# A graph layer with mixture of experts: weight conversion inside the first expert steps, adding scatters in place of a combining stage

## The edit

Each weight tile is now a "unit" (16 in all). Units 0 to 3 are loaded into space of `k.w2` that is not yet in use, and units 4 to 15 into the space of `k.acc`, three at a time, after `acc` has been copied to a DRAM tensor `sums`. Seven units are loaded in the routing, and the rest in the expert steps, at least one step being set aside for each expert. All low parts are made by VectorE. VectorE also multiplies the results with their shares, which are gathered from DRAM. GpSimd scatters the results with an add onto `sums`, each scatter waiting for the one before, and `sums` is copied to the output.

```diff
+UNITS, AHEAD, SPARE_RAW, HEAD = 2 * EXP, 4, 3, 9
+def raw_of(k, u):
+    if u < AHEAD:
+        return k.raw[u]
+    at = (u - AHEAD) % SPARE_RAW * (KT * HID)
+    return k.acc[:].rearrange("p t d -> p (t d)")[:, at:at + KT * HID]
+def fetch(k, a, sp, u):
+    if u >= AHEAD + SPARE_RAW:
+        sp.wait_ge(k.s_lo, u - SPARE_RAW + 1)
...
+def high(nc, k, act, u):
+    act.wait_ge(*raw_sem(k, u))
+    nc.scalar.copy(weight_of(k, u, 0), raw_of(k, u)).then_inc(k.s_hi, 1)
+def low(nc, k, dve, u):
+    dve.wait_ge(k.s_hi, u + 1)
+    nc.vector.tensor_tensor(weight_of(k, u, 1), raw_of(k, u), weight_of(k, u, 0), ALU.subtract).then_inc(k.s_lo, 1)
...
 (feed_forward: up and down of step i)
+        if ready is not None:
+            ready(pe, i, 0)
...
 (route, sync)
-            for e in range(2, EXP):
-                load(e, e % 2)
+            sp.dma_start(k.sums[0:NP, :].rearrange("(t p) d -> p t d", p=P), k.acc[:]).then_inc(s_init, 16)
...
+            for u in range(AHEAD, AHEAD + SPARE_RAW):
+                fetch(k, a, sp, u)
 (route, gpsimd)
-            for e in range(EXP):
-                pool.wait_ge(s_hi2, e + 1)
-                nc.gpsimd.tensor_tensor(k.w2[:, e, 1], raw2[e % 2][:], k.w2[:, e, 0], ALU.subtract).then_inc(s_lo2, 1)
+            pool.wait_ge(s_lists, 1)
+            load_rows(nc, k, 0)
 (route, vector)
-            link(nc.vector.tensor_scalar(per_e[:, 0, :], incl[:, TILES - 1, :], float(MP - 1), None, ALU.add))
+            link(nc.vector.tensor_scalar(per_e[:, 0, :], incl[:, TILES - 1, :], 1.0, float(MP - 1), ALU.max, ALU.add))
-            low1(3)
-            for e in range(4, EXP):
-                low1(e)
 (experts)
+        def ready(pe, i, second):
+            if isinstance(i, int) and i < EXP:
+                pe.wait_ge(k.s_lo, 2 * i + 1 + second)
             def store(i):
-                pool.wait_ge(f.s_y, i + 1)
+                pool.wait_ge(s_y2, i + 1)
+                if i >= 1:
+                    pool.wait_ge(s_store[(i - 1) % 2], 16 * WIDE * ((i - 1) // 2 + 1))
...
-                    nc.gpsimd.indirect_dma_start(k.slots, bass.IndirectOffsetOnAxis(ap=k.slot_i[:, n:n + 1], axis=0),
-                                                 y[:, i % 2, w, :], None).then_inc(s_store[i % 2], 16)
+                    nc.gpsimd.indirect_dma_start(k.sums, bass.IndirectOffsetOnAxis(ap=k.dest_i[:, n:n + 1], axis=0),
+                                                 y[:, i % 2, w, :], None, compute_op=ALU.add).then_inc(s_store[i % 2], 16)
...
+            sp.dma_start(a.out[0:FULL * P, :].rearrange("(p t) d -> p (t d)", p=P),
+                         k.sums[0:FULL * P, :].rearrange("(p t) d -> p (t d)", p=P)).then_inc(s_out, 16)
...
+            def at_step(i):
+                if i == 0:
+                    high(nc, k, act, AHEAD + SPARE_RAW)
+                elif AHEAD + SPARE_RAW + 2 * i < UNITS:
+                    high(nc, k, act, AHEAD + SPARE_RAW + 2 * i - 1)
+                    high(nc, k, act, AHEAD + SPARE_RAW + 2 * i)
...
+                nc.vector.tensor_tensor(y[:, par], y[:, par], part[:, bass.ds(i * WIDE, WIDE)].unsqueeze(2).to_broadcast(
+                    [P, WIDE, D]), ALU.mult).then_inc(s_y2, 1)
+            def aside(i, half):
+                if i == 0:
+                    low(nc, k, dve, AHEAD + SPARE_RAW - 1 + half)
+                elif AHEAD + SPARE_RAW + 2 * i < UNITS:
+                    low(nc, k, dve, AHEAD + SPARE_RAW + 2 * i - 1 + half)
+            for u in range(AHEAD, AHEAD + SPARE_RAW - 1):
+                low(nc, k, dve, u)
...
-def combine(nc, k, a):
-    parts = [range(0, 1), range(1, 3), range(3, 7), range(7, 15), range(15, TILES)]
...
-        combine(nc, k, a)
```

More of the change, by code:

```diff
@@ L135, in row_on_all, with weight_of, raw_sem, load_rows @@
     return v.rearrange("(a d) -> a d", a=1).to_broadcast([P, v.shape[0]])
+def raw_of(k, u):
[3 more added lines that the diff above has]
+    return k.acc[:].rearrange("p t d -> p (t d)")[:, at:at + KT * HID]
+def weight_of(k, u, part):
+    e, second = divmod(u, 2)
+    whole = k.w2[:, e, part].rearrange("p b d -> p (b d)") if second else k.w1[:, e, part].rearrange("p k b m -> p (k b m)")
+    return whole
+def raw_sem(k, u):
+    return (k.s_raw[u], 16) if u < AHEAD else (k.s_raw[(u - AHEAD) % SPARE_RAW], 32 + 16 * ((u - AHEAD) // SPARE_RAW))
+def fetch(k, a, sp, u):
+    e, second = divmod(u, 2)
+    if u >= AHEAD + SPARE_RAW:
+        sp.wait_ge(k.s_lo, u - SPARE_RAW + 1)
+    if second:
+        sp.dma_start(raw_of(k, u).rearrange("p (b d) -> p b d", b=HB), a.e_W2[e].rearrange("(b p) d -> p b d", p=P)).then_inc(
+            raw_sem(k, u)[0], 16)
+    else:
+        sp.dma_start(raw_of(k, u).rearrange("p (k h) -> p k h", k=KT), a.e_W1[e].rearrange("(k p) h -> p k h", p=P)).then_inc(
+            raw_sem(k, u)[0], 16)
+def high(nc, k, act, u):
[4 more added lines that the diff above has]
+    nc.vector.tensor_tensor(weight_of(k, u, 1), raw_of(k, u), weight_of(k, u, 0), ALU.subtract).then_inc(k.s_lo, 1)
+def load_rows(nc, k, i):
+    for w in range(WIDE):
+        n = i * WIDE + w
+        nc.gpsimd.indirect_dma_start(k.xin[:, i % 2, w, :], None, k.tokens, bass.IndirectOffsetOnAxis(
+            ap=k.token_i[:, n:n + 1], axis=0)).then_inc(k.s_load[i % 2], 16)
 def setup(nc, k, a):
@@ L1035, in _, with feed_forward @@
             sums(ITEMS - 1)
-def feed_forward(nc, sb, ps, sem, n, width, name, gelu, weights, b1, xin, landed, gain, words=None):
+def feed_forward(nc, sb, ps, sem, n, width, name, gelu, weights, b1, xin, landed, gain, words=None, head=3, ready=None):
     f = Names()
@@ L1086, in down @@
         pe.wait_ge(s_h, i * 2 + 2)
+        if ready is not None:
+            ready(pe, i, 1)
         steps = [(hx, w2, b) for b in range(HB) for hx, w2 in ((hh, w.w2h), (hh, w.w2l), (hl, w.w2h))]
@@ L1107, in pe_program @@
         up(pe, 0, 0, weights(pe, word(pe, 0))[OWN])
-        steps(1, 1, 2)
-        with pe.Fori(1, (n - 2) // 2) as m:
+        for i in range(1, head, 2):
+            steps(i, 1, 2)
+        with pe.Fori((head - 1) // 2, (n - 2) // 2) as m:
             steps(m * 2 + 1, 1, 2)
@@ L1133, in step @@
                 nc.scalar.copy(hh[:, par, q * half:(q + 1) * half], hf[:, q]).then_inc(s_hhi, 1)
-        for i in range(3 if words is not None else n):
+        for i in range(head if words is not None else n):
             step(i, i % 2)
         if words is not None:
-            by_pairs(act, 3, n, step)
+            by_pairs(act, head, n, step)
     def split_x(dve, i, par, w, which=NEXT):
@@ L1159, in split_h, with dve_program @@
                                     ALU.subtract).then_inc(s_h, 1)
-    def dve_program(dve, before, leave):
+    def dve_program(dve, before, leave, aside=None):
         def step(i, par, ahead=True):
@@ L1167, in step @@
             split_x(dve, i + 1, 1 - par, w)
+            if aside is not None:
+                aside(i, 0)
             split_h(dve, i, par)
+            if aside is not None:
+                aside(i, 1)
             leave(i - 1, 1 - par, w, LAST)
@@ L1175, in dve_program @@
         before(2, 0)
+        if aside is not None:
+            aside(0, 0)
         split_h(dve, 0, 0)
-        for i in range(1, 3 if words is not None else n - 2):
+        if aside is not None:
+            aside(0, 1)
+        for i in range(1, head if words is not None else n - 2):
             step(i, i % 2)
         if words is not None:
-            by_pairs(dve, 3, n - 2, step)
+            by_pairs(dve, head, n - 2, step)
         step(n - 2, n % 2, ahead=False)
@@ L1375, in sem @@
             return own.enter_context(nc.semaphore(name))
-        raw1 = [sb(f"r_raw1{i}", [P, KT, HID]) for i in range(2)]
-        raw2 = [sb(f"r_raw2{i}", [P, HB, D]) for i in range(2)]
+        k.raw = [k.w2[:, EXP - AHEAD + u].rearrange("p n b d -> p (n b d)").bitcast(F32) for u in range(AHEAD)]
         wr = sb("wr", [P, KT, EXP])
@@ L1422, in route @@
         s_flags, s_inv = sem("r_flags"), sem("r_inv")
+        s_share = sem("r_share")
         s_kept = sem("r_kept")
-        s_raw1 = [sem(f"r_s_raw1{i}") for i in range(2)]
-        s_raw2 = [sem(f"r_s_raw2{i}") for i in range(2)]
         s_const, s_cols = sem("r_const"), sem("r_cols")
-        s_hi1, s_hi2, s_lo1, s_lo2 = (sem(n) for n in ("r_hi1", "r_hi2", "r_lo1", "r_lo2"))
+        s_init, s_lists = sem("r_init"), sem("r_lists")
         @block.sync
@@ L1437, in _ @@
                 sp.dma_start(rows_c[lo:lo + EXP * KT, :], v.rearrange("e (k p) -> (e k) p", p=P)).then_inc(s_const, 16)
[L1439 to L1446, removed]
+            for u in range(AHEAD):
+                fetch(k, a, sp, u)
             for c in range(TILES // CHUNK):
@@ L1450, in _ @@
                              xn[:, c * CHUNK:(c + 1) * CHUNK, :]).then_inc(s_kept, 16)
-            for e in range(2, EXP):
-                load(e, e % 2)
+            sp.dma_start(k.sums[0:NP, :].rearrange("(t p) d -> p t d", p=P), k.acc[:]).then_inc(s_init, 16)
```

(142 more changed lines are left out.)

## What the kernel has to compute

```python
logits = xt @ Wr + br
probs = softmax(logits); top_p, top_idx = top_k(probs, 2)
weights = top_p / top_p.sum(axis=-1, keepdims=True)
xn = (xt - mu) * rsqrt(var + LN_EPS)
xe = xn[None] * ln_g[:, None, :] + ln_b[:, None, :]
h = gelu(einsum('end,edh->enh', xe, W1) + b1)      # 256 -> 1024
y = einsum('enh,ehd->end', h, W2) + b2             # 1024 -> 256
out = (weights[:, :, None] * take(y, top_idx)).sum(axis=1)
return x + out
```

## Where the time went without the edit

| What | Measured |
|---|---|
| median of 3 runs | 1293.91 us (1290.12 to 1295.8) |
| the profiled execution: its own time, its span | 1295.54 us, 1293.7 us |
| busy: PE, DVE, ACT, POOL | 983.0, 837.9, 666.6, 582.6 us |
| one weight tile of 1 MB: cast on ACT, subtraction on DVE, on POOL | 1.90, 2.29, 4.06 us |
| issue to landing, median: weight tile of 1 MB, `e_b` of 1 MB, scattered rows | 7.7, 5.2, 2.4 us |
| DVE in the routing: a 128x200 operation alone; the three longest small ones | 0.37 us; 4.10, 4.23, 4.07 us |

### Profiler output for the unedited kernel

One profiled execution on the slowest core, in us unless ns is written; L12 is line 12 of the kernel. 1 busy time (PEld: TensorE's weight loads), 2 busy tenths in 40 slices (PEclk: granted clock), 3 DMA queues, 4 the chain that ended last, 5 costly groups with the idle time before them and its releaser, 6 DMA issues. The chain is left out here.

```text
span 1293.7 us, 30374 instructions
## 1 busy us (share of the span) xinstructions
PE 983.0 (76%) x8471; PEld 840.1 (65%) x8472; DVE 837.9 (65%) x1813; ACT 666.6 (52%) x1826; POOL 582.6 (45%) x595
## 2 busy tenths in 40 slices
PE   4638888887777588774799978113999999999950
PEld 3427777776556466553788978002999988999940
DVE  5647876767777577878798873973544444444426
ACT  4537677765767565653566645222544444444410
POOL 2067777777777667775500002315233333333210
PEclk9859999998989888997899985555999999999985
DMA  5445655555556656550000019143111111111127
GB/s 161 136 135 157 163 153 158 157 153 149 151 142 164 177 140 194 162 158 6 2 0 0 0 44 321 65 158 105 39 49 49 49 49 49 49 49 49 33 79 248
DMA packets 76626, 139.15 MB, mean 108 GB/s; under 512 B 14200, under 2 KB 44612, under 8 KB 76392
## 3 DMA queue, kind: packets, MB, share of 16 engines
q0 software_dynamic: 24960, 69.80, 19.7%
q1 hardware_dynamic: 45634, 62.31, 15.4%
q10 hardware_dynamic: 5926, 5.83, 1.4%
HBM read 119.31 MB, written 18.58 MB: 107 GB/s over the span
## 5 line engine op out<-in xcount | busy, mean ns | idle before, releaser
L641 POOL DMA_INDIRECT rows<-table,src_i x384 | 371.0, 966 | 139.3 <-issue 109.7
L953 PE MATMUL ps_sum<-wx,sel 128*128 128x264 f32 x976 | 268.4, 422 | 74.3 <-DVE wx L711 73.9
L953 PEld LDWEIGHTS ps_sum<-wx,sel 128*128 128x128 f32 x976 | 189.0, 204 | 121.0 <-DVE wx L711 90.9
L834 ACT ACTIVATE sel<-iota_n,dst_e 128x128 f32 x488 | 155.7, 392 | 184.0 <-PE ps_sum L953 163.9
L1128 ACT ACTIVATE e_hf<-e_ps_h,e_b 128x256 f32<-128x256 f32 x256 | 100.1, 473 | 170.3 <-PE e_ps_h L1080 170.3
L711 DVE TENSOR_TENSOR wx<-rows,ps_am 128x1024 f32<-128x1024 f32 x122 | 148.5, 1217 | 40.4 <-ACT ps_am L843 37.9
L1090 PE MATMUL e_ps_y<-w,e_hh 128*128 x1024 | 169.4, 273 | 0.0
L1080 PE MATMUL e_ps_h<-e_xh,w 128*128 128x256 bf16 x1024 | 160.2, 274 | 0.5 <-ACT e_hf L1128 0.5
L1731 POOL DMA_INDIRECT slots<-e_y,slot_i x64 | 63.5, 992 | 210.8 <-DVE e_y L1767 201.0
L1158 DVE TENSOR_TENSOR e_hl<-e_hf,e_hh 128x1024 bf16<-128x1024 f32 x64 | 78.4, 1225 | 115.0 <-ACT e_hh L1133 115.0
L1090 PE MATMUL e_ps_y<-w,e_hl 128*128 x512 | 139.6, 273 | 0.0
(11 more groups left out here) (342 smaller groups left out, 1883.6 us busy)
## 6 DMA issues: line engine op xcount, KB each, us to landing
dst_all<-dst_f SPq DMA_DIRECT2D x98, 256.0 KB
r_raw<-in_L_ffn_W_dram SPq DMA_DIRECT2D x16, 1024.0 KB, 7.7
rows<-table,src_i POOLq DMA_INDIRECT x392
tokens<-w SPq DMA_DIRECT2D x5, 640.0 KB, 10.1
out_dram<-acc ACTq DMA_DIRECT2D x24, 128.0 KB
table<-agg SPq DMA_DIRECT2D x4, 660.0 KB, 4.2
acc<-in_x_dram SPq DMA_DIRECT2D x4, 640.0 KB, 9.0
got<-slots SPq DMA_DIRECT2D x2, 1280.0 KB, 15.8
```

Of the source, the lines that this page charges most:

```text
L641: nc.gpsimd.indirect_dma_start(rows[:, slot, j, :], None, k.table, bass.IndirectOffsetOnAxis(ap=k.src_i[:, j, g:g + 1], axis=0)).then_inc( ...
L834: m = nc.scalar.activation(sel[:, i % RING, j, :], k.iota_n[:, bass.ds(b * P, P)], ACT.Abs, scale=-1.0, bias=k.dst_e[:, j, bass.ds(g, 1)])
L953: m = nc.tensor.matmul(ps_sum[i % 2][:], sel[:, s, j, :], wx[:, s, j, :], start=(j == 0), stop=(j == JG - 1))
```

## Timing with the edit

The kernel now needs 4.4% less time.

The changed kernel takes 1236.96 us (median of 4 runs, 1234.09 to 1240.83), beside 1294.86 us for the kernel before (1290.12 to 1296.53): a ratio of 0.956, 95% interval 0.9522 to 0.9599. The profiled execution took 1235.46 us, with a span of 1233.7 us.

The account below looks back on a forecast made before the run. TensorE was taken as full through 32 expert steps of about 10.97 us, with gains before and after them. Start, converting steps and end summed as 1293.9 - 42 + 6 - 21 = 1237 us, between 1221 and 1266.

Parts of the forecast that it names:

- The lists: Lists of rows made by VectorE before the expert steps: ready near 842 instead of 855.87, without GpSimd's subtractions beside them.
- The first expert matmul: Start of the expert steps: first matmul near 854, 42 us earlier, with two weight subtractions half hidden by the gather.
- The first steps: Steps 0 to 4, converting nine units: VectorE about 10.6 of 10.97 us, fetches waiting for subtractions, 6 us charged.
- The end: After the last expert matmul: adding scatter and copy, about 26 us instead of 47, gaining 21.
- Add, multiply, issue and landing: At the kernel's end, ahead of the copy: these may take 9 us together.
- The copy: Final copy of 3.2 MB at the end: 17 us, at the 5.2 us that one load of 1 MB took.
- The forecast's way to a slower kernel: Expert steps: scatters wait for each other; a 13 us pair loses 65 us, ending near 1302; slower by over 0.5%: 0.10.

## Review

### Why the total came out as predicted, and which step missed

The main cause of the 57.9 us is that stretches in which TensorE mostly stood still became shorter: the end by 26.0 us, the stretch from the lists of rows to the first expert matmul by 20.3, and that from the normalization of the rows to the lists by 12.5. The reading and combining at the end gave way to one copy: from the last matmul to the end it took 47.0 us before and 21.0 after, and with this part kept and the conversion put back as before the kernel took 1272.3 us instead of 1293.74. The conversion of the expert weights no longer stands between the lists and the first expert matmul: with the conversion put in the routing, behind the lists, all on VectorE, and all else as changed, the kernel took 1263.86 us instead of 1236.96, and the first matmul stood 28.1 us later. And the lists came earlier because GpSimd no longer subtracts weights beside VectorE's small operations.

**The lists: forecast 13.9 us earlier, measured 12.5.** The forecast was that GpSimd's weight subtractions held up three small operations of VectorE, for 11.5 us in all, and that one subtraction of VectorE, of 2.29 us, would go as well. The three took 4.10, 4.23 and 4.07 us before, and 0.37, 0.37 and 0.19 after. With three such GpSimd subtractions added to the changed kernel, on tiles that nothing else reads, VectorE lost 11.2 us again (one run). The small rest is a wait of 1.41 us for TensorE that the removed subtraction had covered.

**The first expert matmul: forecast 42 us earlier, measured 32.9 (counted from the normalization of the rows). This is the step that failed.** It put 12 us between the lists and the first matmul, with two weight subtractions on VectorE "half hidden by the gather". They were not hidden: they held up the gather itself. GpSimd's issue of the second step's rows took 5.31 us instead of 0.95, the rows landed late, and the matmul came 19.5 us behind the lists. With those two subtractions moved behind VectorE's preparation of the first step's rows, it came 11.9 us behind: 4.3 of the 7.6 us are the issue, the rest a faster landing. The change also moved the first step's gathers into the routing; no run separates that.

**The first steps: forecast 6 us lost, measured 0.9 over all 32 steps.** The forecast saw VectorE nearly full in the converting steps (10.6 of 10.97 us), and it was (10.58 of 11). But TensorE waited only 0.5 us there. The two runs with an earlier start suggest that the price was covered by the late start rather than absent, as the late start gave fetches, casts and gathers time to get ahead. When the start was brought forward by 7.6 us (counted from the lists), TensorE waited 8.89 us for the gather of the third step's rows, and with that gather issued earlier, 4.76 us for the activation behind a cast of weights; first to last matmul took 360.9 and 357.6 us instead of 352.0. So the missed step and the unseen price belong together. An early start with no conversion in the steps was not run, so how much of this the conversion costs stays open.

**The end: forecast 21 us gained, measured 26.0.** Add, multiply, issue and landing were put at 9 us and took 8.7 (1212.75 to 1221.41). The copy was sized by a load of 1 MB in 5.2 us, thus 17 us for 3.2 MB; from its issue to the end of the span it was 12.3. The copy is the term that was mis-sized.

**The forecast's way to a slower kernel** was that each adding scatter waits for the one before and a pair needs 13 us. It did not come: a pair is issued in 3.4 us and lands in some 4 more (median 3.9 from issue), inside a step of 10.9. Only the last pair waited for the one before it, 2.86 us.

So the forecast had 9.1 us too much gain at the start, 5.1 us too much loss in the steps and 5.0 us too little gain at the end. That these errors cancel is luck, and the total of 1237 us owes its closeness to it.

### What to carry to other kernels

Work that stands between two stages can be moved into the first steps of the later stage where its engines have room; here nine weight tiles went there, and the 32 steps, which TensorE bounds, took 352.0 us with them as without, though the late start helped. When work moves to VectorE, look at what GpSimd issues at that moment: a gather that a whole stage waits for can be held by it. And before a late start is mended, list what else is ready only just in time: here the third gather and a weight cast stood right behind the first wait and took the gain back.

### What the runs showed of the hardware

- An indirect gather that GpSimd began to issue inside a VectorE subtraction with two inputs in SBUF ended 0.82 us after that subtraction did: 866.40 behind 865.58 and 877.06 behind 876.24 in the changed kernel. Begun alone, it took 0.95 us. The Trainium skill ("SBUF — State Buffer", Who interferes with whom) states that such a VectorE instruction contends with a GpSimd instruction that reads SBUF, and that the order of issue decides which one blocks; the trace agrees for these gathers. The gather of 5.31 us began 0.01 us ahead of two such subtractions in a row and ended 0.82 us after the second (852.74 behind 851.92); why it was held through both, no run shows.
- The other way round, operations of VectorE that met a GpSimd subtraction of about 4.1 us ran until its end, even one of 128x8 with one input (3.96 us instead of 0.17). GpSimd memsets of 1.79 and 1.83 us held two operations of 128x25 with one input, for 1.37 and 1.74 us instead of 0.18, while one with two inputs inside the first memset kept its 0.21.
- An adding scatter takes GpSimd 1.55 us to issue where VectorE is idle, against 0.97 for a plain one, and lands after 3.9 us (median) instead of 2.4.
- A DRAM-to-DRAM copy of 3.2 MB took at most 12.3 us, issue and end of the kernel included, or 3.2 MB / 12.3 us = 260 GB/s.
